# A quantised feed-forward in which sigmoids stand ahead of evictions, a weight's rest is taken earlier, and VectorE splits the first part of the last product

## The chip, the cores and the metric

The kernel runs on one core of one Trainium2 chip. The metric is the device time of one execution in microseconds (us), the median of several runs. One further execution was recorded by the profiler. TensorE multiplies matrices, VectorE and ScalarE do element-wise work, GpSimd does a small share of it, SyncE issues the transfers. Each engine takes its own instructions strictly in order, and the engines wait for each other by semaphores.

## The reference

A residual stream `x` of 2 x 1024 tokens of width 256 passes through four layers: a cross attention with 16 wide heads, a mixture of experts, a cross attention with 16 narrow heads, and a quantised feed-forward. Only the last one is touched here:

```python
x = act_qdq(x)
up = act_qdq(x @ lpbq_dequant(w_up).T)
gate = act_qdq(x @ lpbq_dequant(w_gate).T)
sig = fixed_qdq_u16(jax.nn.sigmoid(gate))
gate = act_qdq(gate * sig)
o = act_qdq(gate * up)
return o @ lpbq_dequant(w_down).T
```

`act_qdq` takes the largest magnitude of the whole tensor, divides by it and rounds to a 16-bit grid. So each of the tensors x, gate, up, gate * sig and gate * up has to be complete before its peak is known, and nothing can be made an integer before that. The hidden width is 768.

## The kernel before, in words

The feed-forward is `quantised_ffn_phase`. Hidden values lie transposed, 128 hidden rows on the partitions, six such rows of tiles (`FT`), and 2048 tokens along the free axis. `gate` and `upv` hold 6 x 2048 values on each partition. `NTB` is 4: tokens come in four blocks of 512.

**TensorE** (lines 2202 to 2250) computes the gate half, 24 tiles of 128 x 512, then the upward half, 24 more. Each tile is six matmuls (two pieces of the contraction by three products of a high and a low part) into one of six PSUM banks `pm`. It may run ahead of the evictions by those six banks and no further. At the end it computes the downward product in eight parts (`PARTS`) of two token tiles; a part is 36 matmuls and needs its activations split into a high part `oh` and a rest `ol`.

**ScalarE** (lines 1992 to 2082) evicts every tile (`leave`, L2016). Once the gate's peak is known it walks 12 chunks of 128 x 1024: integers of the gate (`integers`, L2029) and their sigmoid (L2042). In the kernel before, each of the first six chunks begins with four evictions of the upward half. After the sigmoids it copies the downward weight to its high part `wd_h` (L2044), makes integers of `up` (L2051), integers of the product (L2056), and for the end integers of gate * up (L2074) and their high part (L2082).

**VectorE** (lines 2084 to 2200) answers each sigmoid: the sigmoid on its 16-bit grid (L2156), the peak of the chunk before (L2149, `LAG` is 1), and the product of the two integers (L2161). At chunks 1, 3, 5 and 6 (`BLOCK_LEFT`, with `UP_KNOWN` = 6) it also takes the peak over a block of `upv` (L2138, six tiles). `make_scale(U)` stands behind chunk 8. After the twelve chunks it reduces the peak of gate * sig (L2113), gets the scale, and goes on to gate * up (L2180, L2184). At the end it makes the rest `ol` (L2193) and adds each finished part to `x` (L2199).

**GpSimd** (lines 1980 to 1990) reduces each of the five peaks over the partitions (L1983), in the order X, G, U, GS, O, and between U and GS it makes the downward weight's rest `wd_l` (L1988), which needs `wd_h`.

The order within each engine is written out by hand. `wd_h` and `wd_l` lie where the gate's weights lay, so they may only be written once the gate half is done. In the names of the profile, `ffn_wt_h` and `ffn_wt_l` are also `wd_h` and `wd_l`; `yt` is the integers of the gate and of the sigmoid; `res_yh` and `res_yl` are `oh` and `ol`; `ffn_upv` in L2074, L2082 and L2193 is `po_int`, the integers of the end.

Of the kernel before, what the change touches and what calls it, by code (L numbers as in the profile page):

```python
# [6 lines left out]
ACT = mybir.ActivationFunctionType  # L7
# [11 lines left out]
P = 128  # L19
# [8 lines left out]
NTB = B * S // TB  # L28
# [29 lines left out]
def f32(ap):  # L58

    return ap.bitcast(F32)  # L60
# [1798 lines left out]
FT = FF // P  # L1859
# [36 lines left out]
def quantised_ffn_phase(nc, weights, yt, xh, xl, x, ident, out):  # L1896
# [3 lines left out]
    with ExitStack() as stack:  # L1900
        al = Alloc(nc, stack, "ffn")
        gate = al.sb("gate", [P, FT, B * S])
        upv = al.sb("upv", [P, FT, B * S])
# [11 lines left out]
        wd = weights[:, 0, :].rearrange("p (t d) -> p t d", t=FT)  # L1915


        wd_h, wd_l = (w[0][:, :, :].rearrange("p k f -> p (k f)").rearrange("p (t d) -> p t d", t=FT)
                      for w in (wt_h, wt_l))
        oh, ol = ([y[:, i, 0:FT * 2 * P].rearrange("p (t w) -> p t w", t=FT) for i in range(2)] for y in (xh, xl))  # L1920
# [5 lines left out]
        w_low = al.sem("w_low")  # L1926
# [13 lines left out]
        wd_high = al.sem("wd_high")  # L1940
        wd_low = al.sem("wd_low")
        o_int_done = al.sem("o_int_done")
        o_high = al.sem("o_high")
# [5 lines left out]
        X, G, U, GS, O = range(5)  # L1949
# [13 lines left out]
        po_int = up_16[:, HALF_UP:2 * HALF_UP].rearrange("p (t w) -> p t w", t=FT)  # L1963
        UP_KNOWN = FT
# [14 lines left out]
        @block.gpsimd  # L1979
        def _(pool):  # L1980
            def over_partitions(n):
                pool.wait_ge(peaks, n + 1)
                nc.gpsimd.partition_all_reduce(scale[:, n:n + 1], peak1[:, n:n + 1], P, RMAX).then_inc(peak_all, 1)  # L1983

            for n in (X, G, U):
                over_partitions(n)
            pool.wait_ge(wd_high, 1)
            nc.gpsimd.tensor_tensor(wd_l, wd, f32(wd_h), ALU.subtract).then_inc(wd_low, 1)  # L1988
            over_partitions(GS)
            over_partitions(O)  # L1990

        @block.scalar
        def _(act):

            act.sem_inc(up_out, FT)
            done = 0
            for n, (dst, count) in enumerate(((wt_h[0], 3), (wt_h[1], 3), (wd, 3))):
                for i in range(count):
                    done += 1
                    act.wait_ge(w_turned, done)  # L2000
                    src = pm[(done - 1) % 8]
                    if n < 2:

                        for k in range(KT):
                            last = nc.scalar.activation(dst[:, k, i * 2 * P:(i + 1) * 2 * P],
                                                        src[:, k * 2 * P:(k + 1) * 2 * P], ACT.Copy)
                    else:
                        last = nc.scalar.activation(dst[:, 2 * i:2 * i + 2, :].rearrange("p t d -> p (t d)"),
                                                    src[:, :], ACT.Copy)
                    last.then_inc(w_high, 1)  # L2010

            def leave(dst, base, tb, t):

                cols = slice(tb * TB, (tb + 1) * TB) if isinstance(tb, int) else ds(tb * TB, TB)
                act.wait_ge(up_ready, tb * FT + (base + t + 1))
                nc.scalar.activation(dst[:, t:t + 1, cols], pm[t][:, :].unsqueeze(1), ACT.Copy,  # L2016
                                     scale=scale[:, X:X + 1]).then_inc(up_out, 1)

            act.wait_ge(scaled, X + 1)
            with act.Fori(0, NTB) as tb:  # L2020
                for t in range(FT):
                    leave(gate, 0, tb, t)

            def integers(c):
                act.wait_ge(scaled, G + 1)
                if c >= SLOTS:

                    act.wait_ge(p_done, c - SLOTS + 1)
                nc.scalar.activation(g_int[:, c % SLOTS, :], gate_chunk[:, c, :], ACT.Copy,  # L2029
                                     scale=inv[:, G:G + 1]).then_inc(g_int_done, 1)  # L2030


            for c in range(CHUNKS):
                if c < UP_KNOWN:
                    for n in range(4 * c, 4 * c + 4):
                        leave(upv, NTB * FT, n // FT, n % FT)
                if c == 0:
                    integers(0)
                if c + 1 < CHUNKS:
                    integers(c + 1)  # L2040
                act.wait_ge(g_int_done, c + 1)
                nc.scalar.activation(gate_chunk[:, c, :], g_int[:, c % SLOTS, :], ACT.Sigmoid,  # L2042
                                     scale=scale[:, G:G + 1]).then_inc(sig_done, 1)
            nc.scalar.activation(wd_h, wd, ACT.Copy).then_inc(wd_high, 1)  # L2044


            def integers_of_up(first, last):
                for c in range(first, last):
                    if c >= 2:
                        act.wait_ge(u_int_done, (c - 2) // 2 + 1)  # L2050
                    nc.scalar.activation(u_int(c), up_chunk[:, c, :], ACT.Copy,  # L2051
                                         scale=inv[:, U:U + 1]).then_inc(u_int_done, 1)

            def integers_of_product(t):
                act.wait_ge(u_int_done, FT + t + 1)
                nc.scalar.activation(po_int[:, t, :], gate[:, t, :], ACT.Copy,  # L2056
                                     scale=inv[:, GS:GS + 1]).then_inc(p_int_done, 1)

            act.wait_ge(scaled, U + 1)
            integers_of_up(0, 8)  # L2060
            act.wait_ge(scaled, GS + 1)
            integers_of_product(0)
            integers_of_product(1)
            integers_of_up(8, 10)
            integers_of_product(2)
            integers_of_product(3)
            integers_of_up(10, 12)
            integers_of_product(4)
            integers_of_product(5)
            act.wait_ge(scaled, O + 1)  # L2070
            for n in range(PARTS + 1):
                if n < PARTS:
                    cols = slice(n * 2 * P, (n + 1) * 2 * P)
                    nc.scalar.activation(po_int[:, :, cols], gate[:, :, cols], ACT.Copy,  # L2074
                                         scale=inv[:, O:O + 1]).then_inc(o_int_done, 1)
                if n >= 1:
                    m = n - 1
                    act.wait_ge(o_int_done, m + 1)
                    if m >= 2:

                        act.wait_ge(y_ready, m - 1)
                    nc.scalar.activation(oh[m % 2], po_int[:, :, m * 2 * P:(m + 1) * 2 * P], ACT.Copy).then_inc(o_high, 1)  # L2082

        @block.vector
        def _(dve):
# [64 lines left out]
                                               apply_absolute_value=True)  # L2150

            LAG = 1
            BLOCK_LEFT = (1, 3, 5, UP_KNOWN)
            for c in range(CHUNKS):
                dve.wait_ge(sig_done, c + 1)
                nc.vector.tensor_scalar(sg_int[:, c % SLOTS, :], gate_chunk[:, c, :], SIG_STEPS, None,  # L2156
                                        ALU.mult).then_inc(sg_int_done, 1)
                if c >= LAG:
                    peak_of_chunk(c - LAG)
                dve.wait_ge(sg_int_done, c + 1)  # L2160
                nc.vector.tensor_tensor(gate_chunk[:, c, :], g_int[:, c % SLOTS, :], sg_int[:, c % SLOTS, :],  # L2161
                                        ALU.mult).then_inc(p_done, 1)
                if c in BLOCK_LEFT:
                    last = peaks_of_block(U, 1, BLOCK_LEFT.index(c))
                if c == UP_KNOWN:
                    link(last)
                    reduce_peak(U, NTB * FT)
                if c == UP_KNOWN + 2:
                    make_scale(U)
# [19 lines left out]

            for n in range(PARTS + 2):  # L2190
                if n < PARTS:
                    dve.wait_ge(o_high, n + 1)
                    nc.vector.tensor_tensor(ol[n % 2], po_int[:, :, n * 2 * P:(n + 1) * 2 * P], f32(oh[n % 2]),  # L2193
                                            ALU.subtract).then_inc(o_low, 1)
                if n >= 2:
                    m = n - 2
                    dve.wait_ge(y_ready, m + 1)
                    dst = x[:, 2 * m:2 * m + 2, :].rearrange("p t d -> p (t d)")
                    nc.vector.scalar_tensor_tensor(out=dst, in0=pm[m % 4][:, :], scalar=scale[:, O:O + 1],  # L2199
                                                   in1=dst, op0=ALU.mult, op1=ALU.add).then_inc(y_done, 1)  # L2200
# [140 lines left out]
```

## Time and profile before

| | us |
|---|---|
| median of 3 runs | 1567.43 (1566.54 to 1572.8) |
| the profiled execution's own time | 1561.22 |
| its span (first to last instruction) | 1559.4 |
| busy: TensorE / VectorE / ScalarE / GpSimd | 1329.7 / 976.3 / 677.7 / 709.2 |

The feed-forward takes the last 197 us of the span, from about 1362. The busy figures are sums over all four layers, so they say little about this part; in it TensorE works in two blocks, from 1374.6 to 1443.8 and from 1518.0 to 1554.4, and is idle in between. Every time in the rows below is in us from the span's start.

### The profile page before, as it was taken

Reading aid. Unit: us, or ns where it says so; the run is one execution under the profiler, and the core shown is the slowest. Engines: PE = TensorE matmul, PEld = TensorE weight load, DVE = VectorE, ACT = ScalarE, POOL = GpSimd, SP = SyncE. Lnnn points to the kernel's source line nnn. Section 1 sums busy time; section 2 is a strip of 40 time slices with the busy share of each in tenths; the row PEclk is TensorE's granted clock in tenths of the full one; section 3 lists DMA queues with packets and bytes.
Section 4 is the critical chain, followed back from the end, with each engine's and each line's share of the span. In section 5 each row is a group of like instructions: output and inputs, shape, how many; then the busy total and the mean of one; then the engine's idle time right before and its main releaser. Section 6 shows DMA issues by size and latency. Waiting matters only on the chain. (4 is left out here: it accounts for less than half of the span.)

```text
span 1559.4 us, 24540 instructions
## 1 busy us (share of the span) xinstructions
PE 1329.7 (85%) x8338; PEld 822.5 (53%) x8349; DVE 976.3 (63%) x1750; ACT 677.7 (43%) x898; POOL 709.2 (45%) x323
## 2 busy tenths in 40 slices
PE   5969999999999999999999999979997676689008
PEld 4645555555555555555555555547665454468008
DVE  5265565566656656556556556573886789466884
ACT  5224343444443443444434334335554533347653
POOL 3316667577576675676676666632001322100100
PEclk9969999999999999999999999989998988799559
DMA  5420000000000000000000000032002000000001
GB/s 201 178 57 1 16 15 0 15 15 0 15 15 0 15 15 14 1 15 15 0 15 15 0 17 1 1 107 75 1 1 94 1 1 1 1 0 0 0 0 55
DMA packets 38122, 38.49 MB, mean 25 GB/s; under 512 B 2606, under 2 KB 34714, under 8 KB 38068
## 3 DMA queue, kind: packets, MB, share of 16 engines
q1 hardware_dynamic: 38068, 37.75, 7.4%
q8 instruction: 36, 0.59, 0.2%
q14 instruction: 18, 0.15, 0.0%
HBM read 26.49 MB, written 11.12 MB: 24 GB/s over the span
## 5 line engine op out<-in xcount | busy, mean ns | idle before, releaser
L607 POOL TENSOR_TENSOR att_acc<-att_acc,att_probs 128x1024 f32<-128x1024 f32 (+1 forms) x224 | 531.3, 2372 | 85.9 <-ACT att_probs L655 45.7
L711 DVE TENSOR_REDUCE att_mx<-att_side 128x1 f32<-128x512 f32 x528 | 338.9, 686 | 88.0 <-PE att_side L801 86.9
L655 ACT ACTIVATE att_probs<-att_sc 128x1024 f32<-128x1024 f32 x256 | 261.8, 1025 | 227.7 <-PE att_sc L842 218.8
L850 PE MATMUL att_po<-att_probs,att_v 128*64 128x512 f32 (+1 forms) x1152 | 268.4, 601 | 0.0
L602 POOL TENSOR_TENSOR att_acc<-att_probs 128x1024 f32<-128x1024 f32 x32 | 76.6, 2392 | 244.6 <-ACT att_probs L655 244.6
L850 PEld LDWEIGHTS att_po<-att_probs,att_v 128*64 128x64 f32 (+1 forms) x1152 | 74.2, 136 | 143.1 <-issue 133.3
L737 DVE SCALAR_TENSOR_TENSOR res_x<-att_side,att_o_inv,res_x 128x256 f32<-128x256 f32 x264 | 115.6, 479 | 35.5 <-PE att_side L830 25.2
L842 PE MATMUL att_sc<-att_qh,att_kh 64*128 64x512 f32 (+1 forms) x576 | 126.6, 434 | 7.3 <-ACT att_probs L655 2.8
L801 PE MATMUL att_side<-att_kh,att_qh 64*128 64x512 f32 x528 | 123.1, 462 | 6.6 <-DVE att_mx L711 5.4
L842 PE MATMUL att_sc<-att_qh,att_kl 64*128 64x512 f32 (+1 forms) x576 | 115.9, 397 | 0.0
L842 PE MATMUL att_sc<-att_qm,att_onesr 64*128 64x512 f32 (+1 forms) x576 | 115.2, 393 | 0.0
L842 PE MATMUL att_sc<-att_ql,att_kh 64*128 64x512 f32 (+1 forms) x576 | 114.8, 393 | 0.0
L2246 PE MATMUL ffn_pm<-ffn_wt_h,res_yh 128*128 128x256 f32 x96 | 28.1, 293 | 74.1 <-DVE res_yl L2193 74.1
L657 ACT ACTIVATE att_probs<-att_sc,att_mcol 77x1024 f32<-77x1024 f32 x32 | 35.5, 1109 | 112.9 <-PE att_sc L842 112.9
L830 PE MATMUL att_side<-att_wop,att_o_raw 64*128 64x256 f32 x528 | 80.0, 397 | 5.1 <-DVE res_x L737 3.7
L842 PEld LDWEIGHTS att_sc<-att_qh,att_kh 64*128 64x128 f32 (+1 forms) x576 | 53.6, 181 | 55.5 <-issue 47.2
L801 PEld LDWEIGHTS att_side<-att_kh,att_qh 64*128 64x128 f32 x528 | 50.5, 187 | 58.3 <-DVE att_mx L711 52.3
L1983 POOL PARTITION_ALL_REDUCE ffn_scale<-ffn_peak x5 | 2.2, 435 | 159.3 <-DVE ffn_peak L2113 127.9
L797 PE MATMUL att_side<-res_yh,att_wh 128*128 128x512 f32 x136 | 62.2, 457 | 14.5 <-ACT att_wl L622 8.4
L1549 POOL TENSOR_TENSOR nar_pr<-nar_pr,nar_tot 128x1232 f32<-128x1232 f32 x16 | 36.0, 2247 | 83.6 <-DVE nar_tot L1710 83.6
L1147 ACT ACTIVATE moe_hidden<-moe_pup 128x512 bf16<-128x512 f32 (+1 forms) x96 | 50.0, 594 | 46.9 <-PE moe_pup L1384 46.9
L731 DVE RECIPROCAL att_o_inv<-att_side 128x8 f32<-128x8 f32 x33 | 6.8, 207 | 101.3 <-PE att_side L824 101.3
(313 smaller groups left out, 2427.9 us busy)
## 6 DMA issues: line engine op xcount, KB each, us to landing
v_scratch<-val_vs SPq DMA_DIRECT2D x16, 512.0 KB
att_v<-v_scratch SPq DMA_DIRECT2D x16, 512.0 KB
moe_raw<-w_upT SPq DMA_DIRECT2D x2, 1408.0 KB
res_x<-x SPq DMA_DIRECT2D x4, 512.0 KB, 6.8
moe_raw<-w_downT SPq DMA_DIRECT2D x2, 1024.0 KB, 6.5
out<-res_x SPq DMA_DIRECT2D x4, 512.0 KB, 2.9
att_qm<-att_maxrow SPq DMA_DIRECT2D x66, 2.0 KB
wv_raw<-L_xattn_Wkv SPq DMA_DIRECT2D x1, 1024.0 KB
```

The source lines that it names most:

```text
L602: nc.gpsimd.tensor_tensor(a[:, :, :], probs[(j * NKT) % PSLOTS][:, :, :], slot[:, :, :], ALU.add).then_inc(acc_done, 2)
L607: nc.gpsimd.tensor_tensor(a[0:rows, :, :], a[0:rows, :, :], slot[0:rows, :, :], ALU.add).then_inc(acc_done, 1)
L655: nc.scalar.activation(dst, src, ACT.Exp).then_inc(exp_done, 1)
L711: nc.vector.tensor_reduce(mx[:, 4 * head + tile, half:half + 1], bank[:, :], AX.X, ALU.max).then_inc(side_done, 1)
L737: last = nc.vector.scalar_tensor_tensor(out=x[:, tile + at, :], in0=bank[:, at * D:(at + 1) * D], scalar=o_inv[:, 4 * head + local + at:4 ...
L797: last = pe.matmul(bank[:, 0:w], wt[:, k, s, :], rhs, start=(m == 0), stop=(m == 5))
L801: last = pe.matmul(bank[:, :], qh[unit % 2][rows, tile * P:(tile + 1) * P], kh[kslot][rows, half * TB:(half + 1) * TB], start=True, stop=True)
L830: last = pe.matmul(bank[:, tile * D:(tile + 1) * D], o_raw[rows, local * P:(local + 1) * P], wop[rows, :], start=(tile == 0), stop=True, s ...
L842: last = pe.matmul(dst[0:rows, h, :], kk[rows_of[h], cols], qq[rows_of[h], :], start=(m == 0), stop=(m == 3))
L850: last = pe.matmul(po[rows_of[h], :], v[j // 2][0:rows, t, rows_of[h]], pr[0:rows, h, :], start=(t == 0), stop=(t == NKT - 1), skip_group_ ...
L1147: nc.scalar.activation(hidden[n % 2][0:HR[i], i, :], pup[i][0:HR[i], :], ACT.Relu).then_inc(relu_done, 1)
L1549: nc.gpsimd.tensor_tensor(p, p, tot[n % 2][:, :].unsqueeze(2).to_broadcast([P, H1, C]), ALU.mult).then_inc(norm_done, 1)
```

## The change

Four edits, all in `quantised_ffn_phase`.

1. ScalarE evicts three tiles of the upward half, not four, before the gate's first integers. From then on each group of four evictions stands behind the sigmoid of its chunk instead of ahead of the chunk.
2. The copy to `wd_h` moves from behind the twelfth sigmoid to behind the first upward eviction, and GpSimd's `wd_l` moves ahead of the peak of U, behind that of G.
3. VectorE takes the last two block peaks of `upv` at chunks 4 and 5 instead of 5 and 6, and reduces them at chunk 5. `make_scale(U)` stays behind chunk 8.
4. The high part of the end's first part is made by VectorE (a cast of 128 x 1536), and ScalarE leaves it out.

```diff
-            for n in (X, G, U):
-                over_partitions(n)
+            over_partitions(X)
+            over_partitions(G)
             pool.wait_ge(wd_high, 1)
             nc.gpsimd.tensor_tensor(wd_l, wd, f32(wd_h), ALU.subtract).then_inc(wd_low, 1)
+            over_partitions(U)
             over_partitions(GS)
             over_partitions(O)
...
+            act.wait_ge(w_low, 6)
+            leave(upv, NTB * FT, 0, 0)
+            nc.scalar.activation(wd_h, wd, ACT.Copy).then_inc(wd_high, 1)
+            leave(upv, NTB * FT, 0, 1)
+            leave(upv, NTB * FT, 0, 2)
+            taken = 3
+            integers(0)
             for c in range(CHUNKS):
-                if c < UP_KNOWN:
-                    for n in range(4 * c, 4 * c + 4):
-                        leave(upv, NTB * FT, n // FT, n % FT)
-                if c == 0:
-                    integers(0)
                 if c + 1 < CHUNKS:
                     integers(c + 1)
                 act.wait_ge(g_int_done, c + 1)
                 nc.scalar.activation(gate_chunk[:, c, :], g_int[:, c % SLOTS, :], ACT.Sigmoid,
                                      scale=scale[:, G:G + 1]).then_inc(sig_done, 1)
-            nc.scalar.activation(wd_h, wd, ACT.Copy).then_inc(wd_high, 1)
+                for n in range(taken, min(taken + 4, NTB * FT)):
+                    leave(upv, NTB * FT, n // FT, n % FT)
+                taken = min(taken + 4, NTB * FT)
...
-                if n >= 1:
+                if n >= 2:
                     m = n - 1
                     act.wait_ge(o_int_done, m + 1)
+                    act.wait_ge(o_high, m)
...
-            BLOCK_LEFT = (1, 3, 5, UP_KNOWN)
+            BLOCK_LEFT = (1, 3, 4, UP_KNOWN - 1)
...
-                if c == UP_KNOWN:
+                if c == UP_KNOWN - 1:
                     link(last)
                     reduce_peak(U, NTB * FT)
...
                 if n < PARTS:
+                    if n == 0:
+                        dve.wait_ge(o_int_done, 1)
+                        nc.vector.tensor_copy(oh[0], po_int[:, :, 0:2 * P]).then_inc(o_high, 1)
                     dve.wait_ge(o_high, n + 1)
```

ScalarE (ACT) before, from the first upward evictions (`ffn_upv<-ffn_pm`) to the second sigmoid (`ffn_gate<-yt`); `yt<-ffn_gate` are the gate's integers:

```order
L2016 ACTIVATE ffn_upv<-ffn_pm,ffn_scale 128x512 [waits val_stats_done] x4
L2029 ACTIVATE yt<-ffn_gate,ffn_inv 128x1024 [waits val_x_in3] x2
L2042 ACT_TABLE_LOAD
L2042 ACTIVATE ffn_gate<-yt,ffn_scale 128x1024 [waits val_std_done]
L2016 ACTIVATE ffn_upv<-ffn_pm,ffn_scale 128x512 [waits val_stats_done] x4
L2029 ACTIVATE yt<-ffn_gate,ffn_inv 128x1024 [waits val_x_in3]
L2042 ACTIVATE ffn_gate<-yt,ffn_scale 128x1024 [waits val_std_done]
```

The same place in the changed kernel, whose line numbers are higher by 1 to 4 here:

```order
L2017 ACTIVATE ffn_upv<-ffn_pm,ffn_scale 128x512 [waits val_stats_done,val_x_in0]
L2037 ACTIVATE ffn_wt_h<-wts_weights 128x1536
L2017 ACTIVATE ffn_upv<-ffn_pm,ffn_scale 128x512 [waits val_stats_done] x2
L2030 ACTIVATE yt<-ffn_gate,ffn_inv 128x1024 [waits val_x_in3] x2
L2046 ACT_TABLE_LOAD
L2046 ACTIVATE ffn_gate<-yt,ffn_scale 128x1024 [waits val_std_done]
L2017 ACTIVATE ffn_upv<-ffn_pm,ffn_scale 128x512 [waits val_stats_done] x4
L2030 ACTIVATE yt<-ffn_gate,ffn_inv 128x1024 [waits val_x_in3]
L2046 ACTIVATE ffn_gate<-yt,ffn_scale 128x1024 [waits val_std_done]
```

Three evictions instead of four stand ahead of the first sigmoid, and the weight's copy `ffn_wt_h<-wts_weights` is new among them.

GpSimd (POOL) over the whole feed-forward; `ffn_scale<-ffn_peak` are the five peaks, `ffn_wt_l` is `wd_l`:

```order
 L1983 ISA
-L1983 ISA ffn_scale<-ffn_peak 128x1 [waits val_x_in1] x3
+L1983 ISA ffn_scale<-ffn_peak 128x1 [waits val_x_in1] x2
 L1988 ISA
 L1988 TENSOR_TENSOR ffn_wt_l<-wts_weights,ffn_wt_h 128x1536 [waits val_c_ready]
 L1983 ISA
-L1983 ISA ffn_scale<-ffn_peak 128x1 [waits val_x_in1] x2
+L1983 ISA ffn_scale<-ffn_peak 128x1 [waits val_x_in1] x3
```

The subtraction stands one peak earlier. An `ISA` instruction without operands stands where GpSimd goes from one kind of work to the other, in both kernels.

ScalarE at the end, before: two integers, then a high part (`res_yh`), then in turn.

```order
L2074 ACTIVATE ffn_upv<-ffn_gate,ffn_inv 128x6x256 [waits val_x_in3]
L2074 ACTIVATE ffn_upv<-ffn_gate,ffn_inv 128x6x256
L2082 ACTIVATE res_yh<-ffn_upv 128x1536 [waits val_cturned]
L2074 ACTIVATE ffn_upv<-ffn_gate,ffn_inv 128x6x256
```

After, on VectorE (DVE), the first rows of the end:

```order
L2201 CAST res_yh<-ffn_upv 128x1536 [waits val_cturned,val_x_in3]
L2203 TENSOR_TENSOR res_yl<-ffn_upv,res_yh 128x1536 [waits val_ct_done] x3
L2209 SCALAR_TENSOR_TENSOR res_x<-ffn_pm,ffn_scale,res_x 128x512 [waits val_w_split]
```

The cast that made `oh` of the first part is now VectorE's, directly ahead of its rest; ScalarE has three integers in a row in its place.

## Rows read from the trace of the kernel before

**Rows 1.** Busy time of the engines by stretch (busy us, instructions), granted TensorE clock.

```profile
1460.00:1480.00 20.00, 0.00 (x0) 0.00 (x0) 19.18 (x22) 12.91 (x12) 4.76 (x3) 0.50 0.00 0
...
1520.00:1540.00 20.00, 20.00 (x161) 20.00 (x161) 8.97 (x8) 11.76 (x9) 0.00 (x0) 0.94 0.09 27
```

**Rows 2.** Chain of waits in order of time: start, duration, what.

```profile
1374.64 69.19 PE ffn_pm L2234 x288
...
1449.60 3.26 DVE ffn_peak L2138
...
1517.95 36.40 PE ffn_pm L2246 x288
```

**Rows 3.** Timeline of VectorE, chunks 1 to 12: start, duration, instruction, [idle before].

```profile
1421.30 0.69 DVE L2156 TENSOR_SCALAR yt<-ffn_gate 128x1024 uint16<-128x1024 f32 x1 [5.69 <-ACT ffn_gate L2042]
1422.03 1.23 DVE L2161 TENSOR_TENSOR ffn_gate<-yt 128x1024 f32<-128x1024 int16 x1
1425.61 0.69 DVE L2156 TENSOR_SCALAR yt<-ffn_gate 128x1024 uint16<-128x1024 f32 x1 [2.35 <-ACT ffn_gate L2042]
...
1435.49 0.69 DVE L2156 TENSOR_SCALAR yt<-ffn_gate 128x1024 uint16<-128x1024 f32 x1 [0.80 <-ACT ffn_gate L2042]
...
1446.65 0.69 DVE L2156 TENSOR_SCALAR yt<-ffn_gate 128x1024 uint16<-128x1024 f32 x1 [2.08 <-ACT ffn_gate L2042]
...
1468.08 3.92 DVE L2156 TENSOR_SCALAR yt<-ffn_gate 128x1024 uint16<-128x1024 f32 x1
...
1478.41 0.17 DVE L2113 TENSOR_REDUCE ffn_peak<-ffn_peak 128x1 f32<-128x12 f32 x1
```

**Rows 4.** Timeline of GpSimd in the feed-forward.

```profile
1369.14 0.38 POOL L1983 PARTITION_ALL_REDUCE ffn_scale<-ffn_peak  x1 [31.40 <-issue]
1414.87 0.35 POOL L1983 PARTITION_ALL_REDUCE ffn_scale<-ffn_peak  x1 [45.36 <-DVE ffn_peak L2113]
...
1467.08 4.37 POOL L1988 TENSOR_TENSOR ffn_wt_l<-wts_weights,ffn_wt_h 128x1536 fp32r<-128x1536 f32 x1 [7.07 <-ACT ffn_wt_h L2044]
```

**Rows 5.** Timeline of VectorE ahead of that: block start, and the gate's scale.

```profile
1362.79 4.42 DVE L2115 TENSOR_REDUCE ffn_peak<-yt 128x2 f32<-128x4096 f32 x1 [2.32 <-PEq L45]
...
1415.45 0.16 DVE L2105 RECIPROCAL ffn_inv<-ffn_scale 128x1 f32<-128x1 f32 x1
```

**Rows 6.** Timeline of ScalarE, first upward evictions to second sigmoid.

```profile
1411.78 0.69 ACT L2016 ACTIVATE ffn_upv<-ffn_pm,ffn_scale 128x512 f32<-128x512 f32 x1 [0.61 <-PE ffn_pm L2234]
...
1415.96 0.69 ACT L2016 ACTIVATE ffn_upv<-ffn_pm,ffn_scale 128x512 f32<-128x512 f32 x1 [0.71 <-PE ffn_pm L2234]
1416.55 2.18 ACT L2029 ACTIVATE yt<-ffn_gate,ffn_inv 128x1024 int16<-128x1024 f32 x2
...
1420.04 1.15 ACT L2042 ACTIVATE ffn_gate<-yt,ffn_scale 128x1024 f32<-128x1024 int16 x1
...
1424.41 1.16 ACT L2042 ACTIVATE ffn_gate<-yt,ffn_scale 128x1024 f32<-128x1024 int16 x1
```

**Rows 7.** Timeline of ScalarE: sixth sigmoid, weight's copy, product's integers, end.

```profile
1445.48 1.14 ACT L2042 ACTIVATE ffn_gate<-yt,ffn_scale 128x1024 f32<-128x1024 int16 x1
...
1465.28 1.47 ACT L2044 ACTIVATE ffn_wt_h<-wts_weights 128x1536 fp32r<-128x1536 f32 x1
...
1480.01 3.90 ACT L2056 ACTIVATE ffn_upv<-ffn_gate,ffn_inv 128x2048 int16<-128x2048 f32 x2 [4.95 <-DVE ffn_inv L2108]
...
1511.53 3.04 ACT L2074 ACTIVATE ffn_upv<-ffn_gate,ffn_inv 128x1536 int16<-128x1536 f32 x2 [15.90 <-DVE ffn_inv L2108]
1514.48 1.47 ACT L2082 ACTIVATE res_yh<-ffn_upv 128x1536 fp32r<-128x1536 int16 x1
```

**Rows 8.** VectorE's first rest of the end, and two casts by line (durations in ns, min/median/max).

```profile
1516.05 1.76 DVE L2193 TENSOR_TENSOR res_yl<-ffn_upv,res_yh 128x1536 fp32r<-128x1536 int16 x1 [4.55 <-ACT res_yh L2082]
...
L2130 DVE CAST res_yh<-ffn_upv x4: 694/694/696, 1372.5 to 1380.4; 128x1024 fp32r<-128x1024 int16 x4
...
L294 DVE CAST val_wh<-wv_raw x1: 1218/1218/1218, 15.8 to 15.8; 128x2048 fp32r<-128x2048 f32 x1
```

## The prediction

> **What bounds the kernel now.** I read the busy time by stretch first. From 1460 to 1480 VectorE works 19.18 of 20 us and TensorE none of it [rows 1]. The chain of waits says the same of the whole part: TensorE's 288 matmuls of the two upward halves, 69.19 us from 1374.64, then a stretch in which ScalarE and VectorE answer each other, then TensorE's 36.40 us from 1517.95 [rows 2]. In the middle VectorE has the most work, so its timeline was next. There the reader is to see three kinds of loss between the second chunk (1425.61) and the reduction of the product's peak (1478.41) [rows 3]: two waits for a sigmoid, 0.80 us ahead of 1435.49 and 2.08 ahead of 1446.65, and one instruction that takes 3.92 us where its siblings take 0.69. GpSimd's timeline explains the last one: its subtraction for the downward weight runs from 1467.08 to 1471.45 [rows 4], and VectorE's 3.92 us end at 1472.00, 0.55 after it. ScalarE's timeline shows why the sigmoids are late: four evictions stand ahead of each of the first six [rows 6].
>
> **Edits 1 and 3: sigmoids ahead, peaks of U earlier.** The gate's scale is known at 1415.61 (the reciprocal at 1415.45 and its 0.16) [rows 5]. ScalarE then still evicted a fourth tile at 1415.96 and began the gate's integers at 1416.55 [rows 6]. Tiles come 1.39 apart ((1415.96 - 1411.78) / 3), so the third is evicted by about 1415.1 and the integers can begin at 1415.7, some 0.8 earlier. What follows up to the second sigmoid (two integers, the table load, a sigmoid, four evictions, one integer) is the same in both orders. So the second sigmoid moves from 1424.41 to 1423.6 and VectorE's second chunk from 1425.61 to 1424.8.
>
> From there on I sum VectorE's own work. 1478.41 - 1425.61 is 52.8. Off go the two waits, counted with the 0.09 by which rows of neighbours overlap (0.9 and 2.2), and the 3.2 that the long instruction lost (3.92 - 0.69): 46.5 remain. The change adds nothing to it; edit 3 only puts the block peaks one chunk sooner. Do the waits return? The sixth sigmoid started at 1445.48 [rows 7], behind the eviction of the last tile. Now only 23 tiles stand ahead of it and it starts 1.4 earlier, at 1444.1, done at 1445.2. VectorE comes to it after four more chunks and three block peaks (52.8 of before up to 1446.65 is 21.04, less 0.9 of wait, plus one block peak of 3.26 [rows 2] that the new order puts ahead, less the other wait of 2.2): about 21.2 after its second chunk, at 1446.0 or later. That wait is gone. At the fourth sigmoid some 0.3 can remain. TensorE needs a bank freed six tiles back: the fourth tile's eviction, now behind the first sigmoid, ends near 1421.0, and its tenth tile starts near 1422.9 (1411.78 + 9 x 1.39, less the 1.4 that it takes). So TensorE doesn't stop.
>
> **Edit 2: the weight's copy and rest.** The copy (1.47 [rows 7]) goes into ScalarE's gaps between evictions, 1412.35 to 1413.8; the tile ready at 1413.17 is evicted 0.6 late and the next is on time. Cost nothing; without these gaps it would cost 1.4 on the first sigmoid. The long instruction's 3.2 goes from 1468, where VectorE is never idle. Where does the subtraction go? It stands behind the gate's peak, which ended at 1415.22 [rows 4]. But GpSimd also has an instruction without operands at each turn from one kind of work to the other. Its first peak ran at 1369.14, "issue", 6.35 after the block began (VectorE's first instruction 1362.79 [rows 5]), though VectorE had made its value by about 1367.4 (1362.79 + 4.42 and a small one); and the subtraction came 7.07 after the peak of U. I take 6.4 to 7.1 for the turn, so the subtraction is ready to start between 1421.6 and 1422.3. VectorE's first chunk works until 1422.4 (1422.03 + 1.23 - 0.83 [rows 3]). Then the subtraction may keep VectorE out for 3.2, as before, until 1425.6, and the second chunk, due at 1424.8, loses 0.8. Bounds of that term: 0 (no clash) and 3.2 (a clash with something that everybody waits for, below). I take 0.8, in which case the 0.3 at the fourth sigmoid is swallowed. The peak of U comes at about 1453, with 20 us to turn back.
>
> The sum of this stretch: 1425.6 + 46.5 = 1472.1 against 1478.41, so 6.3 earlier. Without the clash 1424.8 + 0.3 + 46.5 = 1471.6, so 6.8.
>
> Is something else late then? ScalarE must have eight integers of `up` (two of this size take 2.18 with the overlap [rows 6], so 1.04 each, 8.3) done between the scale of U and the product's scale. U's scale stands three chunks and one peak ahead of the end of the stretch: 1472.1 - 3 x 2.87 - 1.2 = 1462.3 (a chunk is 46.5 less four block peaks of 3.26 and 1.9 of single ones, over 11); ScalarE is through at 1470.6, and is wanted at 1473.7 (the 1.6 from 1478.41 to 1480.01). 3.1 of cover are left, where ScalarE idled 4.95 before [rows 7]. If it were gone, each us over it would be one on the end.
>
> **Edit 4: VectorE's cast.** From ScalarE's first integers of the end (1511.53) to TensorE's start (1517.95) are 6.42: two integers 2.95, the high part 1.47, the rest 1.76, and hand-overs [rows 7, 8]. Now: one integer (1.56), 0.1, the cast, 0.04, the rest (1.76), 0.14. The cast of 1536 is not in the trace; casts of 1024 and 2048 took 0.694 and 1.218 [rows 8], which gives 0.96. The bound above is 1.76, what the rest of the same size takes. With 0.96 the sum is 4.56, so 1.9 earlier (1.1 at the other bound). The second part's high value comes from ScalarE behind three integers, its rest about 7.8 after the start; TensorE, which begins at 4.6 and spent over 6 us on its first part, wants it at 10.8. From there TensorE sets the pace as before.
>
> **Sum.** 6.3 + 1.9 = 8.2. The profiled execution's own time, 1561.22, becomes 1553.0. The median of the runs shown is 6.2 above that execution (1567.43); I take the difference off it as it is: 1559.2.
>
> **The rivals.**
> (A) The turn is short and the subtraction starts at once, at 1415.3, beside the two small instructions that make the gate's scale. If VectorE is kept out of them for 3.2, first sigmoid and second chunk come at 3.2 later: 1428.0 + 46.5 = 1474.5, 3.9 earlier than before, with the end 5.8: 1561.6. For it: the 3.92 row shows that GpSimd can hold VectorE. Against it: the 6.35 and 7.07 gaps, and that VectorE's instruction is released first, by the peak's own end.
> The Trainium skill ("SBUF — State Buffer", Who interferes with whom) says that a `tensor_scalar` between SBUF operands can need the port pair that VectorE shares with GpSimd, and that whoever issues first holds it for the whole instruction. By that rule the small `tensor_scalar` of the gate's scale could be kept out; without it only the large ones could.
> (B) The sigmoids stay the later ones: evictions still wait for tiles, and VectorE keeps its 0.9 and 2.2. Then only the first 0.8, the 3.2 and the end's 1.9 come: 5.9, 1561.5. Against it stand the margins above, 0.8 us at the sixth sigmoid.
> (C) The cast gives nothing, because TensorE's start is held by something else: 6.3, 1561.1. Against: before the first matmul the chain has only the rest and its high part.
> (D) Slower. TensorE's clock: the downward product began at half clock (0.50, the 1.2 GHz level), after 74 us of idling, and 1520 to 1540 shows 0.94 [rows 1], so about 4.4 us of the 36.40 were at half. Were it granted the full clock only after four parts, these would take 17 more, less the 2.2 already in: 14.9 - 8.2 is 6.7 slower, 1574.1. It decides from about 16 us more at half clock. Against: the idle time ahead is nearly the same, and nothing of TensorE's own work changes.
>
> **Chances.** Forecast 0.60, (A) 0.14, (B) 0.13, (C) 0.09, (D) 0.04. The first four end between 1558 and 1562, and the runs shown scatter by some us, so the range is 1555.5 to 1564.0. About 0.5% (7.8 us) is what a measurement can tell from no change. The forecast lies just past it; I give a little over half of its chance to "faster", and a third of that of (A) to (C), since runs scatter upwards too: 0.45 faster, 0.51 within 0.5%, 0.04 slower.
>
> **What would show it.** Right: VectorE's second chunk at about 1424.8 to 1425.6, no wait for a sigmoid over 0.5 after it, no 3.9 us instruction at 1468, GpSimd's subtraction starting past 1421, the reduction of the product's peak at about 1472, ScalarE idle some 3 us ahead of the product's integers, and 4.6 us from the end's first integers to the first matmul. Wrong: a gate's scale later than 1416, a tile of the upward half that starts late, integers of `up` that run into the product's, or a cast near 1.8 us.

## The result, and the profile after

| | before | changed |
|---|---|---|
| median of 14 runs, us | 1564.51 (1560.27 to 1572.8) | 1555.84 (1551.46 to 1564.55) |
| ratio of the changed kernel to the one before | | 0.9948, 95% interval 0.9927 to 0.9970 |
| profiled execution's span, us | 1559.4 | 1562.8 |

The changed kernel is 0.52% faster, 8.1 us of 1564.5; the interval reaches from 0.30% to 0.73%. The span of its profiled execution is longer all the same. The feed-forward begins 11 us later in it (VectorE's first instruction at 1373.84, at 1362.79 before), and nothing ahead of that was changed. A span of one execution can't decide a change of 8 us here. So I compare a stretch inside the feed-forward: from ScalarE's first upward eviction to VectorE's last addition to `x`. It is 142.60 us before (1411.78 to 1554.38) and 134.18 in the changed kernel (1423.50 to 1557.68), 8.4 less. Each is read from one profiled execution.

The timeline of ScalarE in the changed kernel (start, duration, instruction, idle before), against [rows 6, 7]:

```profile
1423.50 0.69 ACT L2017 ACTIVATE ffn_upv<-ffn_pm,ffn_scale 128x512 f32<-128x512 f32 x1 [0.67 <-PE ffn_pm L2244]
1424.08 1.48 ACT L2037 ACTIVATE ffn_wt_h<-wts_weights 128x1536 fp32r<-128x1536 f32 x1
1425.46 1.45 ACT L2017 ACTIVATE ffn_upv<-ffn_pm,ffn_scale 128x512 f32<-128x512 f32 x2
1427.30 2.19 ACT L2030 ACTIVATE yt<-ffn_gate,ffn_inv 128x1024 int16<-128x1024 f32 x2 [0.39 <-DVE ffn_inv L2112]
...
1435.17 1.16 ACT L2046 ACTIVATE ffn_gate<-yt,ffn_scale 128x1024 f32<-128x1024 int16 x1
...
1485.46 3.89 ACT L2062 ACTIVATE ffn_upv<-ffn_gate,ffn_inv 128x2048 int16<-128x2048 f32 x2 [3.03 <-DVE ffn_inv L2115]
...
1516.97 4.50 ACT L2080 ACTIVATE ffn_upv<-ffn_gate,ffn_inv 128x1536 int16<-128x1536 f32 x3 [15.89 <-DVE ffn_inv L2115]
```

The weight's copy lies between evictions. The gate's integers now wait for the gate's scale (0.39 idle), no longer for a tile. Counted from the first eviction the second sigmoid starts after 11.67, where it was 12.63.

VectorE and GpSimd in the same execution, against [rows 3, 4]:

```profile
1432.79 1.23 DVE L2168 TENSOR_TENSOR ffn_gate<-yt 128x1024 f32<-128x1024 int16 x1
1436.37 1.74 DVE L2163 TENSOR_SCALAR yt<-ffn_gate 128x1024 uint16<-128x1024 f32 x1 [2.35 <-ACT ffn_gate L2046]
...
1446.41 0.68 DVE L2163 TENSOR_SCALAR yt<-ffn_gate 128x1024 uint16<-128x1024 f32 x1
...
1458.66 0.68 DVE L2163 TENSOR_SCALAR yt<-ffn_gate 128x1024 uint16<-128x1024 f32 x1
...
1483.92 0.17 DVE L2120 TENSOR_REDUCE ffn_peak<-ffn_peak 128x1 f32<-128x12 f32 x1
```

```profile
1426.53 0.35 POOL L1983 PARTITION_ALL_REDUCE ffn_scale<-ffn_peak  x1 [46.19 <-DVE ffn_peak L2120]
1434.04 3.52 POOL L1988 TENSOR_TENSOR ffn_wt_l<-wts_weights,ffn_wt_h 128x1536 fp32r<-128x1536 f32 x1 [7.16 <-issue]
```

The fourth and the sixth sigmoid (1446.41, 1458.66) are waited for no longer. The long instruction now stands at the second chunk, and is 1.74 instead of 3.92: it starts at 1436.37 while GpSimd's subtraction runs until 1437.56, and ends 0.55 after that, just as the one of 3.92 did in [rows 3, 4]. The end, on VectorE and TensorE, against [rows 2, 8]:

```profile
1518.65 0.96 DVE L2201 CAST res_yh<-ffn_upv 128x1536 fp32r<-128x1536 int16 x1 [1.71 <-ACT ffn_upv L2080]
1519.64 1.76 DVE L2203 TENSOR_TENSOR res_yl<-ffn_upv,res_yh 128x1536 fp32r<-128x1536 int16 x1
...
1557.68 0.75 DVE L2209 SCALAR_TENSOR_TENSOR res_x<-ffn_pm,ffn_scale,res_x 128x512 f32<-128x512 f32 x1 [3.56 <-PE ffn_pm L2256]
```

```profile
1521.55 0.55 PE L2256 MATMUL ffn_pm<-ffn_wt_h,res_yh 128*128 128x256 f32 x1 [66.08 <-DVE res_yl L2203]
```

The cast takes 0.96, and TensorE starts 4.58 after 1516.97.

### The profile page after: what moved, and what is told of

It reads as the page before. It is cut to its first block and busy times, and to the rows that moved or that the text cites. A ratio compares the mean times of both kernels' runs of the same rounds, so it can differ in the third digit from the quotient of the medians.

```text
span 1562.8 us, 24542 instructions
## 1 busy us (share of the span) xinstructions
PE 1339.6 (86%) x8338; PEld 830.5 (53%) x8349; DVE 974.6 (62%) x1751; ACT 676.9 (43%) x897; POOL 710.0 (45%) x323
```

## The experiments

Each line of this table comes from one profiled execution, and all its figures are differences of starts in timelines: the first upward eviction, the reduction of the product's peak, the product's first integers, the end's first integers, the first matmul of the end, the last addition.

| kernel | to the peak | to the integers | to the end | to the matmul | to the last | stretch |
|---|---|---|---|---|---|---|
| before | 66.63 | 1.60 | 31.52 | 6.42 | 36.43 | 142.60 |
| changed | 60.42 | 1.54 | 31.51 | 4.58 | 36.13 | 134.18 |
| e1: edit 2 undone | 62.96 | 1.60 | 31.53 | 4.57 | 36.11 | 136.77 |
| e2: edits 1 and 3 undone | 63.34 | 1.53 | 31.52 | 4.58 | 37.18 | 138.15 |
| e3: edit 4 undone | 60.26 | 1.54 | 31.51 | 6.42 | 36.54 | 136.27 |
| e4: rest ahead of the gate's peak | 68.75 | 1.53 | 31.52 | 4.57 | 36.97 | 143.34 |
| e5: rest beside a block peak | 59.86 | 1.53 | 31.51 | 4.58 | 36.32 | 133.80 |
| e6: e5, hand-overs in halves | 59.78 | 1.54 | 30.71 | 2.74 | 36.90 | 131.67 |
| e7: e6, TensorE kept busy ahead of the end | 59.78 | 1.53 | 30.70 | 2.65 | 35.47 | 130.13 |
| e8: e7, and ahead of the gate half | 59.86 | 1.53 | 30.70 | 2.77 | 35.36 | 130.22 |

The three columns in the middle repeat to about 0.1 us wherever nothing in them was changed, and the one to the peak to 0.16 (60.26 in e3). The one to the last addition spreads by about 1 us, and e6 says why. So a difference of a few tenths in the stretch alone decides nothing; the column that an edit touches does.

The kernels e1 to e4 and e7 were timed in one execution each (1558.07, 1554.90, 1559.70, 1564.33 and 1554.76 us). That is too little for a ratio: e2, whose stretch is 4 us longer than the changed kernel's, came out below the changed kernel's median. What these five show, they show by their timelines. The ratios of e5, e6 and e8 are to executions of the kernel before taken along with them, whose medians were 1568.09, 1568.09 and 1562.03.

### e1: the weight's rest in its late place

```diff
             over_partitions(G)
-            pool.wait_ge(wd_high, 1)
-            nc.gpsimd.tensor_tensor(wd_l, wd, f32(wd_h), ...)
             over_partitions(U)
+            pool.wait_ge(wd_high, 1)
+            nc.gpsimd.tensor_tensor(wd_l, wd, f32(wd_h), ...)
...
             leave(upv, NTB * FT, 0, 0)
-            nc.scalar.activation(wd_h, wd, ACT.Copy).then_inc(wd_high, 1)
...  (and this line again behind the loop over the chunks)
```

> The changed kernel with edit 2 alone undone: the downward weight's copy is again behind the twelfth sigmoid, and its rest behind the peak of U. Measured is the stretch from the first upward eviction to the last addition to x: 142.6 us in the kernel before, 134.2 in the changed one. Theory (GpSimd's subtraction keeps VectorE out, 3.2 us in the late place, 1.05 in the early one): one long VectorE instruction of about 3.9 us near the ninth chunk, none at the second, and 136.3 to 137.3 in all, the upper end if GpSimd's 7.1 us turn back makes the peak of the product wait. Rival (the place doesn't matter, since ScalarE's sigmoids are the limit anyway): 134.2.

The stretch is 136.77, 2.6 more, as the theory has it. GpSimd and VectorE in e1:

```profile
1465.86 3.43 POOL L1989 TENSOR_TENSOR ffn_wt_l<-wts_weights,ffn_wt_h 128x1536 fp32r<-128x1536 f32 x1 [9.70 <-ACT ffn_wt_h L2050]
1477.69 0.38 POOL L1983 PARTITION_ALL_REDUCE ffn_scale<-ffn_peak  x1 [8.40 <-DVE ffn_peak L2120]
```

```profile
1465.97 4.40 DVE L2168 TENSOR_TENSOR ffn_gate<-yt 128x1024 f32<-128x1024 int16 x1
...
1436.68 0.69 DVE L2163 TENSOR_SCALAR yt<-ffn_gate 128x1024 uint16<-128x1024 f32 x1 [0.30 <-ACT ffn_gate L2045]
```

The instruction kept out is another one than I expected: VectorE's product of two integer tensors, which starts 0.11 after GpSimd and takes 4.40 instead of 1.21, 3.2 more. The peak waited for its value (8.40, VectorE), not for GpSimd's turn. The second VectorE row is earlier in the same run: without a collision at the second chunk there is a wait of 0.30 for the fourth sigmoid, which is the 0.3 of the prediction. So e1 also gives the price of the early collision: to the peak 62.96 - 3.19 = 59.77 without any, 60.42 with it, 0.65 net. The 1.05 of holding swallows the 0.30 of waiting, which costs 0.39 with the 0.09 by which rows of neighbours overlap.

### e2: evictions ahead of the sigmoids

```diff
-            leave(upv, NTB * FT, 0, 1)
-            leave(upv, NTB * FT, 0, 2)
-            taken = 3
+            for n in (1, 2, 3):
+                leave(upv, NTB * FT, 0, n)
             integers(0)
             for c in range(CHUNKS):
+                if 0 < c < UP_KNOWN:
+                    for n in range(4 * c, 4 * c + 4):
+                        leave(upv, NTB * FT, n // FT, n % FT)
...
-            BLOCK_LEFT = (1, 3, 4, UP_KNOWN - 1)
+            BLOCK_LEFT = (1, 3, 5, UP_KNOWN)
```

> The changed kernel with edits 1 and 3 undone: four evictions ahead of each of the first six sigmoids, block peaks at chunks 1, 3, 5 and 6; the weight's copy stays early. Stretch: 134.2 in the changed kernel. Theory: the first sigmoid comes 0.8 later, VectorE's waits of 0.9 and 2.2 return, and the collision's 1.05 is swallowed by one of them: 137.0 (136.8 to 138.2). Rival (the order of evictions gives nothing and the gain was the subtraction's place alone): 134.2 to 134.7.

To the peak it takes 2.9 more (63.34), as in the theory (0.8 + 0.9 + 2.2 - 1.05 = 2.85); the rival's nothing is out. The second chunk starts 13.77 after the first eviction, where it is 12.87 in the changed kernel and 13.83 in the one before. The rows show the rest: of VectorE's two waits one came back (2.06, ahead of the sixth sigmoid's chunk), and the other is swallowed by the collision at the second chunk (1.57 instead of 0.69).

```profile
1420.39 4.32 POOL L1988 TENSOR_TENSOR ffn_wt_l<-wts_weights,ffn_wt_h 128x1536 fp32r<-128x1536 f32 x1 [7.11 <-issue]
```

```profile
1420.11 1.23 DVE L2167 TENSOR_TENSOR ffn_gate<-yt 128x1024 f32<-128x1024 int16 x1
...
1423.69 1.57 DVE L2162 TENSOR_SCALAR yt<-ffn_gate 128x1024 uint16<-128x1024 f32 x1 [2.35 <-ACT ffn_gate L2048]
...
1444.71 0.69 DVE L2162 TENSOR_SCALAR yt<-ffn_gate 128x1024 uint16<-128x1024 f32 x1 [2.06 <-ACT ffn_gate L2048]
```

Here GpSimd came second (1420.39 against 1420.11), and it is GpSimd's row that is longer, 4.32 instead of 3.43. VectorE's product had 0.95 us left when GpSimd started, and GpSimd's row is 0.89 longer. Whoever starts later is kept out until the other's instruction has ended. A further 1.05 of the stretch is TensorE's at the end (37.18), where the edit changed nothing; see e6.

### e3: the first high part on ScalarE

```diff
-                    if n == 0:
-                        dve.wait_ge(o_int_done, 1)
-                        nc.vector.tensor_copy(oh[0], po_int[:, :, 0:2 * P]).then_inc(o_high, 1)
...
-                if n >= 2:
+                if n >= 1:
```

> The changed kernel with edit 4 undone: ScalarE makes the high part of the end's first part again. Theory: 6.4 us instead of 4.6 from the end's first integers to the first matmul, and the stretch 1.8 longer, 136.0. Rival (TensorE's slow stretch at the start eats the difference, or something else holds its start): 134.2 to 134.7.

From the end's first integers to the first matmul it takes 6.42 again, to the hundredth what it was before, and the stretch is 2.1 longer, of which 0.4 is the end's own spread. GpSimd in e3:

```profile
1426.72 3.76 POOL L1988 TENSOR_TENSOR ffn_wt_l<-wts_weights,ffn_wt_h 128x1536 fp32r<-128x1536 f32 x1 [6.76 <-issue]
```

Its turn took 6.76 here, with the same code as in the changed kernel (7.16). So the turn itself varies by some 0.4 us, and with it the start of the subtraction and what it costs at the second chunk.

### e4: the rest ahead of the gate's peak

```diff
-            over_partitions(G)
             pool.wait_ge(wd_high, 1)
             nc.gpsimd.tensor_tensor(wd_l, wd, f32(wd_h), ...)
+            over_partitions(G)
```

> The changed kernel with GpSimd's subtraction ahead of the gate's peak instead of behind it. Nothing else differs. Theory (going from the subtraction to a peak takes GpSimd 7.1 us): the subtraction runs from 2.2 to 5.7 us after the first upward eviction, the gate's peak comes 12.7 after it instead of 3.0, TensorE stops for want of banks, and the stretch is some 8.5 longer, 142.8 (141 to 144). Rival (the turn is short, and the 7.16 us gap before the subtraction has another cause): the peak is 2.7 late, the stretch 135.8.

The stretch is 143.34, longer than before the change. GpSimd in e4:

```profile
1416.30 3.51 POOL L1987 TENSOR_TENSOR ffn_wt_l<-wts_weights,ffn_wt_h 128x1536 fp32r<-128x1536 f32 x1 [45.37 <-ACT ffn_wt_h L2037]
1425.58 0.38 POOL L1983 PARTITION_ALL_REDUCE ffn_scale<-ffn_peak  x1 [5.78 <-issue]
```

The turn from a subtraction to a peak takes 5.78, less than the 7.1 that I had taken for both directions, so the gate's peak is 11.4 behind the first eviction (1414.14) and not 12.7. The rival's 5.7 is far off. TensorE waited 6.47 us for a bank:

```profile
1431.65 0.79 PE L2244 MATMUL ffn_pm<-res_yh,ffn_wt_h 128*128 x1 [6.47 <-ACT ffn_upv L2017]
```

The place of one GpSimd instruction against one other costs 9.2 us of the stretch (143.34 against 134.18), 8.3 of it up to the peak and 0.8 in the end's own spread.

### e5: the rest beside a block peak

```diff
             pool.wait_ge(wd_high, 1)
+            pool.wait_ge(p_done, 2)
             nc.gpsimd.tensor_tensor(wd_l, wd, f32(wd_h), ...)
```

> The changed kernel, with one wait more: GpSimd's subtraction starts only once VectorE's second chunk is done, that is beside the first block peak (a tensor_reduce of 3.26 us). Theory (a reduction isn't kept out by GpSimd, a tensor_scalar and a tensor_tensor are): the reduction keeps its 3.3 us, the second chunk's long instruction (1.74) is back at 0.69, a wait of 0.3 for the fourth sigmoid shows up, and the stretch from first upward eviction to last addition is 133.4 instead of 134.2. Rival (GpSimd slows any instruction of VectorE): the reduction grows to 5 us or more and the stretch to 135 or more.

```profile
1433.76 3.54 POOL L1989 TENSOR_TENSOR ffn_wt_l<-wts_weights,ffn_wt_h 128x1536 fp32r<-128x1536 f32 x1 [12.61 <-DVE ffn_gate L2169]
```

```profile
1433.51 3.35 DVE L2146 TENSOR_REDUCE ffn_peak<-ffn_upv 128x6 f32<-128x3072 f32 x1
1436.77 1.07 DVE L2164 TENSOR_SCALAR yt<-ffn_gate 128x1024 uint16<-128x1024 f32 x1
```

The reduction keeps its 3.35 with GpSimd beside it for all but its first 0.25 us. The subtraction outlasts it by 0.4, and that much the next instruction is held (1.07 against 0.69). This covers the wait of 0.3 for the fourth sigmoid, which I had expected to show up and which didn't. To the peak it takes 0.56 less, and the stretch is 133.80, 0.4 less; I had expected 0.8. Against the kernel before the ratio is 0.9928 (0.9901 to 0.9955), which can't be told from the changed kernel's.

### e6: hand-overs in halves

```diff
+            for h in range(2):
+                cols = slice(h * P, (h + 1) * P)
+                nc.scalar.activation(po_int[:, :, cols], gate[:, :, cols], ...).then_inc(half_int, 1)
...
+                        for h in range(2):
+                            dve.wait_ge(half_int, h + 1)
+                            nc.vector.tensor_copy(oh[0][:, :, cols], po_int[:, :, cols]).then_inc(half_high, 1)
+                            dve.wait_ge(half_high, h + 1)
+                            nc.vector.tensor_tensor(ol[0][:, :, cols], ...).then_inc((half_low, o_low)[h], 1)
...
                 for a in range(2):
+                    if n == 0:
+                        pe.wait_ge((half_low, o_low)[a], 1)
...  (and the product's first integers as two of 128 x 1024)
```

> As e5, and two hand-overs are cut in halves: the product's first integers (128 x 2048) go as two of 1024, and the end's first part goes in two halves of 128 tokens through ScalarE, VectorE and TensorE. Theory: VectorE starts the product 1.0 earlier; TensorE starts 2.6 us after the end's first integers instead of 4.6 and isn't held by the second half, which is ready 1.4 us after the first while the first half keeps TensorE for 3.8. Stretch 130.5, whole kernel 0.75% (0.55 to 0.95) faster than the kernel before. Rival (the clock's slow time at TensorE's start simply begins earlier and lasts longer, or fixed costs of the doubled instructions eat it): 132.5 or more, no faster than the changed kernel.

Both hand-overs are shorter: 30.71 instead of 31.51 (0.8 of the 1.0 expected), and 2.74 instead of 4.58 (2.6 expected). But the end took 36.90, and the stretch is 131.67, between theory and rival. The ratio to the kernel before is 0.9925 (0.9897 to 0.9953). That is the 0.75% which I had expected, but the stretch is 1.2 us over the 130.5 behind that figure, so part of the agreement is luck. It can't be told from e5's ratio. TensorE's clock in e6 (columns: stretch, length, busy of the five engines, granted clock, DMA):

```profile
1507.00:1512.50 5.50, 5.49 (x26) 5.50 (x27) 3.06 (x3) 4.81 (x4) 0.00 (x0) 0.50 0.00 0
1512.50:1515.00 2.50, 2.50 (x22) 2.50 (x22) 0.00 (x0) 0.90 (x1) 0.00 (x0) 0.99 0.00 0
```

For the first 5.5 us of the end TensorE was granted 0.50 of its clock, the 1.2 GHz level, then 0.99. In the eight executions up to here the time from the first matmul of the end to the first that is fast (under 0.36 us) was 4.41 (before), 2.91 (changed), 3.76, 6.11, 4.62, 4.83, 3.33 and 5.47 (e1 to e6). The time to the last addition goes up with it, though not exactly: 36.13 with 2.91, 36.11 with 3.76, 36.54 with 4.62, 36.90 with 5.47, 37.18 with 6.11. So most of that column's spread is the clock's. It doesn't follow the idle time ahead (66.08 us of it ahead of the 2.91, 62.80 ahead of the 5.47); what sets it stays open.

### e7 and e8: TensorE busy ahead of its work

```diff
             pe.wait_ge(wd_low, 1)
+            pe.wait_ge(peaks, O + 1)
+            for _ in range(9):
+                pe.matmul(pm[7][:, :], wt_h[1][:, 0, 0:P], wt_h[1][:, 1, 0:TB], start=True, stop=True)
```

e8 adds seven of the same in front of the gate half.

> As e6, and TensorE does nine extra matmuls of 128 x 512, whose result nobody reads, in its idle time between the last peak and the first matmul of the end. They are surplus work. Over the eight runs so far TensorE's first 2.9 to 6.1 us of the end were at half clock. Theory (the clock rises after TensorE has been busy for a few us, wherever that work comes from): the extra matmuls take 3.9 us at half clock, end 0.2 before the real ones are due, and at most 2.5 us of the end remain at half clock: first matmul to last addition 34.5 to 35.8 instead of 36.1 to 37.2. Rival (the rise hangs on something else, as the time since the upward half): 36.1 or more, and later by what the extra work overruns.

> As e7, with seven such matmuls also ahead of the gate half, in the 3.2 us in which TensorE waits for the first block of x's integers. Theory: the half-clock time at the start of the gate half (about 4.3 us in the kernel before) shrinks to 1 or less, so that from VectorE's first instruction of the feed-forward to the first upward eviction it takes 47.2 to 47.8 instead of 49.0 to 49.7; whole kernel 0.9% faster than the kernel before (0.65 to 1.15), the fastest so far. Rival (no effect on the clock): 49.0 or more, and no faster than e6.

TensorE in e7, by instruction and by stretch:

```profile
1508.53 3.88 PE L2276 MATMUL ffn_pm<-ffn_wt_h 128*128 128x512 f32 x9 [58.84 <-DVE ffn_peak L2136]
1512.39 0.39 PE L2287 MATMUL ffn_pm<-ffn_wt_h,res_yh 128*128 128x256 f32 x1
1512.62 0.28 PE L2287 MATMUL ffn_pm<-ffn_wt_l,res_yh 128*128 128x256 f32 x1
```

```profile
1510.00:1512.00 2.00, 2.00 (x6) 1.58 (x5) 1.19 (x2) 2.00 (x3) 0.00 (x0) 0.52 0.00 0
1512.00:1514.00 2.00, 2.00 (x15) 1.61 (x14) 1.76 (x3) 2.00 (x2) 0.00 (x0) 1.00 0.00 0
...
1516.00:1518.00 2.00, 1.31 (x11) 1.10 (x10) 1.61 (x1) 2.00 (x2) 0.00 (x0) 1.00 0.00 0
```

The surplus matmuls take the slow time on themselves: they run at 0.50 to 0.52 of the clock, and the real ones at 1.00. After a first one of 0.39 these take 0.28 us a piece, where the changed kernel's first took 0.55 and the next eleven 0.40 to 0.42. The end takes 35.47 and 35.36, below all eight executions without the surplus work (36.11 to 37.18), so the theory holds and the rival is out. The third stretch shows what is late next: TensorE is busy 1.31 of 2 us, because for 0.69 us the second part's rest isn't ready.

In e8 the gate half gains too:

```profile
1368.06 2.73 PE L2260 MATMUL ffn_pm<-ffn_wt_h 128*128 128x512 f32 x7 [2.65 <-DVE ffn_wt_l L2146]
1371.28 0.79 PE L2271 MATMUL ffn_pm<-res_yh,ffn_wt_h 128*128 x1 [0.50 <-DVE res_yl L2154]
```

```profile
1370.00:1372.00 2.00, 1.50 (x4) 0.69 (x4) 1.97 (x3) 0.00 (x0) 0.00 (x0) 0.50 0.00 0
1372.00:1374.00 2.00, 2.00 (x10) 1.61 (x9) 1.97 (x3) 0.50 (x1) 0.00 (x0) 0.94 0.00 0
```

The first real matmul starts at 1371.28 and about 0.9 us of the gate half are left at the lower level, where it was 4.4 in the kernel before and 5.7 in the changed one. From VectorE's first instruction to the first upward eviction it takes 47.65, against 48.99 before and 49.66 in the changed kernel; in the seven others it took 49.06 to 49.78. e8 is the fastest kernel here: 1547.96 us median, ratio to the one before 0.9912 (0.9883 to 0.9941), as expected (0.9% faster). Its interval overlaps with that of the changed kernel, so over that one it is faster by the timelines (4 us in the stretch, 1.3 to 2.0 ahead of it), not proven by the medians.

## Why the prediction came out as it did

The time lies in the range (1555.84, stated 1555.5 to 1564.0), but only 0.34 us inside its low end. The change from before was forecast as 8.2 us and measured as 8.1 by the ratio and 8.4 in the stretch. Step by step:

- **Edits 1 and 3.** Forecast 6.3 to the product's peak together with edit 2, measured 66.63 - 60.42 = 6.21. The waits for the fourth and sixth sigmoid went, and e2 puts 2.9 on them and the earlier start. Two errors in this sum nearly cancel, which is luck: the second chunk came 0.96 earlier, counted from the first eviction, not 0.8, and the collision there took 1.05, not 0.8. The rest of VectorE's own work is the 46.5 of the forecast (47.55 - 1.05). TensorE didn't stop. e2 undoes edits 1 and 3 together, so no run shows the share of either alone.
- **Edit 2.** GpSimd's turn was read as 6.4 to 7.1 us out of two idle times of its timeline, and measured as 7.16 (7.11 in e2, 6.76 in e3); the subtraction ran into the second chunk. Its size was off: I wrote 0.8, or 0.5 net of the wait that it swallows, and the instruction lost 1.05, or 0.65 net by e1. I also took one figure for both directions of the turn: the 6.35 was a way back, which e4 shows as 5.78. And I named only the large `tensor_scalar` as what can be held; in e1 a `tensor_tensor` was.
- **Cover.** ScalarE idles 3.03 ahead of the product's integers, 3.1 was forecast.
- **Edit 4.** 1.84 for 1.9, and the cast 0.96 as interpolated.
- **The step that missed** is the base of the forecast. It goes through one profiled execution (1561.22, which "becomes 1553.0") and adds 6.2 to reach the median of three runs, so in effect it is 1567.43 - 8.2 = 1559.2. With 14 runs the kernel before came to 1564.51, 2.9 lower. From that base the same sum gives 1556.3, and 1555.84 was measured. One execution is no base either: the changed kernel's profiled one took 1564.55, 8.7 above its median. The start of the feed-forward lay between 1359.4 and 1373.8 in the ten executions profiled, with the same code ahead of it; why it moves is open. TensorE's time at the lower clock adds its own spread, about 1 us at the end (36.11 to 37.18) and 0.8 us ahead of the first upward eviction (48.99 to 49.78).
- **Rivals.** (A) did not happen: the subtraction was 7 us away from the gate's scale. e4 shows what comes of putting it ahead of the gate's peak, by the turn and not by a collision: 11.4 instead of 3.0 to the peak. The rule of the Trainium skill that I had weighed for it ("SBUF — State Buffer", Who interferes with whom: whoever issues first holds the shared port pair for its whole instruction) was borne out in other places: VectorE's instruction with two inputs was held by GpSimd in e1 and held GpSimd in e2, the large `tensor_scalar` was held in the changed kernel, and the reduction of e5 was not. Whether the small `tensor_scalar` of a scale would be held no run shows. (B) is out by the rows of the fourth and sixth sigmoid, (C) by e3. (D)'s mechanism is real, but 3 to 6 us of half clock at the end (2.91 in the changed kernel, 4.41 before) are far from the 16 more that it would have needed.
- **Chances.** I had "within 0.5%" a little ahead of "faster" (0.51 to 0.45). The measured 0.52% is on the other side of that line by 0.02, which neither the forecast nor the measurement can tell apart.

## What to carry to other kernels

Where two engines answer each other chunk by chunk, put what the next engine waits for ahead of what merely frees a buffer, as long as the buffers last; and sum the waiting engine's own work to see which waits come back. An instruction of GpSimd has two prices that its duration doesn't show: the turn between kinds of work, and what it keeps VectorE out of. In these traces it did least harm beside a reduction (e5), and some 7 us away from anything awaited. Where a change touches 10% of a kernel that scatters by some us, compare a stretch with its ends inside the changed part.

## What the runs showed of the hardware

- GpSimd needed 6.8 to 7.2 us from a partition reduction to a subtraction (7.16 in the changed kernel, 7.11 in e2, 6.76 in e3) and 5.78 from a subtraction back to a reduction (e4).
- GpSimd's subtraction of 128 x 1536 and VectorE's instructions kept each other out by order of start: VectorE's product of two tensors took 4.40 instead of 1.21 (e1), its `tensor_scalar` 3.92 (before) and 1.74 (changed) instead of 0.69, GpSimd's own 4.32 instead of 3.43 (e2). A VectorE reduction beside it kept its 3.35 (e5).
- After an idle time of 63 to 74 us TensorE worked at 0.50 of its clock, the 1.2 GHz level, for the first 2.9 to 6.1 us. Nine unneeded matmuls (3.88 us) ahead of the work moved that time out of it; seven (2.73 us) ahead of the gate half left about 0.9 us of it there, where it had been 4.4 and 5.7.
